# Turning a graph's adjacency in 32x32 blocks on VectorE instead of 128x128 on TensorE

## The chip, the cores and the metric

One Trainium2 chip, one of its cores. The metric is the device time of one execution in microseconds (us), the median over runs.

## What is computed

A block of a graph network, two adjacency layers and a routed feed-forward layer behind them. N = 2048 nodes, D = 256 features, all in fp32; `adj` is a dense 2048x2048 matrix (16.8 MB), not symmetric in its values.

```python
def gnn(x, adj, W1, b1, W3, b3, Wf, bf):        # x is layer-normed
    h = relu(adj @ (x @ W1) + b1)
    h = relu(adj @ (h @ W3) + b3)
    return tanh(h @ Wf + bf)
x = x + gnn(layernorm(x), adj, ...)
# 8 experts, each token takes the best 2 of layernorm(x) @ gate_w, softmax over the two
x = x + sum over experts e of (silu(xn @ W1[e]) * (xn @ W3[e])) @ W2[e] * comb[:, e]
```

## The kernel before

P = 128 partitions, NT = 16 tiles of 128 nodes, CT = 4 tiles to a block row of CW = 512 nodes, NC = 4 block rows, S1 = 64 blocks to a layer. fp32 products are made of three: every operand is split into a part `hi`, rounded to the matmul's type fp32r, and the rest `lo`; a product is hi*hi + hi*lo + lo*hi.

The kernel is one program for each engine, with every order written out by hand and semaphores between them. The main loop `for s in range(2 * S1)` runs on TensorE, ScalarE and VectorE over the same 128 blocks: layer, block row `c` (512 output nodes) and `jb` (128 nodes to be summed over). `product(s)` (L1415) takes Z tile `jb` (hi and lo) as stationary and the 128x512 block of the transposed adjacency (hi and lo, from `ring`, three slots deep) as moving operand: six matmuls of 512 columns, into the two banks of `acc`, summed over the 16 blocks of a block row.

The adjacency lies in SBUF as `adj_s`, 16 tiles of [128, 2048] fp32, the whole of it. In layer 1 each block is transposed on the way:

- TensorE, `transpose_block(s + 2)` (L1400): four 128x128 transposes into one of the two banks `tp`, two blocks ahead of the product.
- ScalarE, `hi_of_block` (L596): copies that bank into the ring's hi part (L606) and also back over the same place of `adj_s` (L607), so that layer 2 finds the adjacency transposed.
- VectorE, `lo_of_block` (L917): lo = adj_s - hi, into the ring (L926).

In layer 2 ScalarE makes the hi part out of `adj_s` (L609), VectorE the lo part.

Beside this, in block row 0 of layer 1, x is normed by groups of four tiles on VectorE (`x_norm`, L891; two statistics parts and a scaling part), each tile is transposed (`x_T`) and multiplied by W1 (`z1_rows`, L1388) on TensorE, and split into the hi and lo part of Z on ScalarE and VectorE (`x_T_lo` L906, `z1_lo` L912). VectorE also splits the bias `bf` (L1120 to L1124) and W3 (L1170) there. In block rows 1 to 3, and in block row 0 of layer 2, the block row before is finished: `hidden1` on ScalarE (relu and bias, at jb 1 and 2, four activations), `h_lo` on VectorE (jb 3), `z2_rows` on TensorE (L1440, jb 4 and 5: four tiles of h @ W3), `z2_out` on VectorE (L939, jb 5 and 6: bank to SBUF). In block row 3, `z_hi` on ScalarE and `z_lo` on VectorE split twelve of these tiles for layer 2.

SyncE issues all loads in order: x group 0 (512 KB), W1, the first four tiles of the adjacency in two halves of columns (512 KB each, rows of 4 KB), an x group after each half, then a tile of 1 MB (rows of 8 KB) at a time, at most two in flight; before tile 14 it waits for the last z1, as `x_in` lies over tiles 14 and 15. Layer 2 is followed by the routing, the experts' weights (split as above) and the experts' products; the change leaves those parts as they are.

Of the kernel before, what the change touches and what calls it, by code (L numbers as in the profile page):

```python
# [14 lines left out]
def gnn_and_routed_ffn(nc, x, adj, W1, b1, W3, b3, Wf, bf, gate_w, EW1, EW2, EW3, out):  # L15
# [19 lines left out]
    HW = 512  # L35
    RING = 3
# [13 lines left out]
    with ctx:  # L50
# [126 lines left out]
        tp = [bank[4], bank[5]]  # L177
# [30 lines left out]
        s_adj0 = [sem(f"s_adj_row{t}") for t in range(CT)]  # L208
        s_adj = [sem("s_adj_even"), sem("s_adj_odd")]
# [79 lines left out]

        def expert_load(sp, e, n):  # L290
# [53 lines left out]
        def _(sp):  # L344
            xv = x.rearrange("(t p) d -> p t d", p=P)
            adj_rows = adj.rearrange("(t p) n -> t p n", p=P)
            def x_load(g):
                sp.dma_start(x_in[:, CT * g:CT * (g + 1), :], xv[:, CT * g:CT * (g + 1), :]).then_inc(s_x[g], 16)
# [7 lines left out]
            for half in range(2):  # L356
                cols = slice(half * N // 2, (half + 1) * N // 2)
                for t in range(CT):
                    if half == 1:
                        sp.wait_ge(s_adj0[t], 16)  # L360
                    sp.dma_start(adj_s[:, t, cols], adj_rows[t, :, cols]).then_inc(s_adj0[t], 16)
                x_load(half + 1)

            for t in range(CT, NT):
                if t < CT + 2:
                    sp.wait_ge(s_adj0[t - CT], 32)
                else:
                    sp.wait_ge(s_adj[t % 2], 16 * ((t - CT) // 2))
                if t == CT + 1:
                    x_load(3)  # L370
                if t == CT + NC:
# [207 lines left out]
        def _(act):  # L579
# [16 lines left out]
            def hi_of_block(s):  # L596

                layer, c, jb = s // S1, s % S1 // NT, s % NT
                blk = adj_s[:, CT * c:CT * (c + 1), jb * P:(jb + 1) * P]
                dst = ring[:, s % RING, 0, :].rearrange("p (i n) -> p i n", i=CT)  # L600
                if s >= RING:
                    act.wait_ge(s_mm, s - RING + 1)
                if layer == 0:
                    act.wait_ge(s_tp, s + 1)
                    src = tp[s % 2][:, :].rearrange("p (i n) -> p i n", i=CT)
                    nc.scalar.copy(dst, src).then_inc(s_hi, 1)  # L606
                    nc.scalar.copy(blk, src).then_inc(s_adjT, 1)  # L607
                else:
                    nc.scalar.copy(dst, blk).then_inc(s_hi, 1)  # L609

            def hidden1(c, f):
# [8 lines left out]
                for out_f in (hTs[:, 0, f, :], hTf[:, 1, f, :]):  # L620
                    last = nc.scalar.activation(out_f, acc[c % 2][f][:, :], ACT.Relu, bias=bT[:, 0, f:f + 1])
                last.then_inc(s_h1, 1)

            def hidden2(c):
# [9 lines left out]
                last.then_inc(s_h2, 1)  # L634

# [230 lines left out]
        def _(dve):  # L866
# [50 lines left out]
            def lo_of_block(s):  # L917
                layer, c, jb = s // S1, s % S1 // NT, s % NT
                if layer == 0:
                    dve.wait_ge(s_adjT, s + 1)  # L920
                else:
                    dve.wait_ge(s_hi, s + 1)
                hi = ring[:, s % RING, 0, :].bitcast(F32).rearrange("p (i n) -> p i n", i=CT)
                lo = ring[:, s % RING, 1, :].rearrange("p (i n) -> p i n", i=CT)
                src = adj_s[:, CT * c:CT * (c + 1), jb * P:(jb + 1) * P]
                nc.vector.tensor_tensor(lo, src, hi, ALU.subtract).then_inc(s_lo, 1)  # L926
# [226 lines left out]
            for s in range(2 * S1):
                layer, c, jb = s // S1, s % S1 // NT, s % NT
                if s == S1:
                    dve.wait_ge(s_adjT, S1)
                lo_of_block(s)
                if s == 0:
# [14 lines left out]
                if NT <= s < S1 + NT:  # L1173
# [200 lines left out]
        def _(pe):  # L1374
# [25 lines left out]
            def transpose_block(s):  # L1400
                c, jb = s // NT, s % NT
                if c == 0 and jb % (NT // 2) == 0:
                    for t in range(CT):
                        pe.wait_ge(s_adj0[t], 16 * (jb // (NT // 2) + 1))
                if c >= 1 and jb == 0:
                    for par in range(2):
                        pe.wait_ge(s_adj[par], 16 * (CT * c // 2))
                if s >= 2:
# [356 lines left out]
```

## Time and profile before

| | us |
|---|---|
| median of 3 runs | 667.93 |
| the runs | 666.84, 667.93, 889.08 |
| the profiled execution, its own time | 665.48 |
| its span in the profile | 663.4 |

| engine | busy us | share of the span |
|---|---|---|
| PE (TensorE matmul) | 612.1 | 92% |
| PEld (TensorE weight load, beside PE) | 519.3 | 78% |
| DVE (VectorE) | 340.9 | 51% |
| ACT (ScalarE) | 312.9 | 47% |
| POOL (GpSimd) | 146.6 | 22% |

The profile is one execution, and its times are us from the span's start unless marked ns. L12 is line 12 of the kernel before. A line is where an instruction was written; `out<-in` names its tiles. The chain is the work that ended last, followed back step by step to what released it. The granted clock (PEclk) is a share of TensorE's full speed.

### The profile page before, as it was taken

Reading aid. Unit: us, or ns where it says so; the run is one execution under the profiler, and the core shown is the slowest. Engines: PE = TensorE matmul, PEld = TensorE weight load, DVE = VectorE, ACT = ScalarE, POOL = GpSimd, SP = SyncE. Lnnn points to the kernel's source line nnn. Section 1 sums busy time; section 2 is a strip of 40 time slices with the busy share of each in tenths; the row PEclk is TensorE's granted clock in tenths of the full one; section 3 lists DMA queues with packets and bytes.
Section 4 is the critical chain, followed back from the end, with each engine's and each line's share of the span. In section 5 each row is a group of like instructions: output and inputs, shape, how many; then the busy total and the mean of one; then the engine's idle time right before and its main releaser. Section 6 shows DMA issues by size and latency. Waiting matters only on the chain.

```text
span 663.4 us, 11473 instructions
## 1 busy us (share of the span) xinstructions
PE 612.1 (92%) x3472; PEld 519.3 (78%) x3473; DVE 340.9 (51%) x752; ACT 312.9 (47%) x589; POOL 146.6 (22%) x143
## 2 busy tenths in 40 slices
PE   3999999999999989989888999999999999999970
PEld 3888888887868666768776898888888888888860
DVE  4875444464555775645744333337333736377620
ACT  2667474765545474355522332345234526356520
POOL 3000000000000505036445222331333134223222
PEclk9999999999999999999989999999999999999985
DMA  8993000020002763422163111216211715376312
GB/s 306 377 381 151 1 0 1 1 96 0 1 32 64 166 184 102 131 65 44 13 205 82 18 27 33 34 24 213 32 32 19 218 32 150 87 216 165 79 30 33
DMA packets 35315, 63.74 MB, mean 96 GB/s; under 512 B 5018, under 2 KB 27164, under 8 KB 33724
## 3 DMA queue, kind: packets, MB, share of 16 engines
q1 hardware_dynamic: 26620, 52.32, 23.6%
q0 software_dynamic: 8224, 10.53, 9.5%
q8 instruction: 22, 0.36, 0.2%
q10 hardware_dynamic: 432, 0.39, 0.2%
q14 instruction: 17, 0.14, 0.1%
HBM read 54.02 MB, written 10.26 MB: 97 GB/s over the span
## 4 chain that ended last, share of the span: by engine, by line
PE 84%; DVE 5%; ACT 4%; issue 3%; DMA 1%; another core or an unknown queue 1%; POOL 0%; POOLq 0%; ACTq 0%; DVEq 0%
PE bank L1566 42%; PE bank L1435 8%; PE bank L1437 8%; PE bank L1436 8%; PE bank L1411 4%; PE bank L1613 4%; PE bank L1462 3%; PE bank L1396 2%; PE bank L1448 2%; PE bank L1559 1%; DVE ring L926 1%; PE bank L1486 1%; PE bank L1460 1%; DVE ew L1258 1%; PE bank L1637 1%
## 5 line engine op out<-in xcount | busy, mean ns | idle before, releaser
L1566 PE MATMUL bank<-ew,xeT 128*128 128x512 f32 x840 | 203.8, 397 | 4.0 <-DVE ew L1258 2.1
L1566 PEld LDWEIGHTS bank<-ew,xeT 128*128 128x128 f32 x840 | 155.8, 189 | 36.2 <-issue 4.1
L926 DVE TENSOR_TENSOR ring<-adj_s,ring 128x512 fp32r<-128x512 f32 x128 | 87.5, 688 | 77.8 <-ACT adj_s L607 42.3
L1435 PE MATMUL bank<-ring,Z 128*128 128x512 f32 x256 | 110.0, 430 | 6.3 <-DVE ring L926 4.7
L1566 PE MATMUL bank<-ew,heT 128*128 128x256 f32 x840 | 110.6, 289 | 4.7 <-issue 2.3
L1566 PEld LDWEIGHTS bank<-ew,heT 128*128 128x128 f32 x840 | 104.3, 194 | 6.2 <-issue 6.0
L1437 PE MATMUL bank<-ring,Z 128*128 128x512 f32 x256 | 100.9, 394 | 0.0
L1436 PE MATMUL bank<-ring,Z 128*128 128x512 f32 x256 | 100.2, 391 | 0.0
L523 POOL DMA_INDIRECT out<-y_st,idx_st x29 | 45.5, 1570 | 190.7 <-ACT y_st L759 168.8
L490 POOL DMA_INDIRECT slot_rows<-val,route x32 | 34.8, 1087 | 218.6 <-issue 217.7
L765 ACT ACTIVATE sil<-bank 128x512 f32<-128x512 f32 x58 | 34.7, 599 | 86.1 <-PE bank L1566 86.1
L1269 DVE TENSOR_TENSOR heT<-bank,heT 128x512 fp32r<-128x512 f32 x58 | 37.3, 685 | 64.9 <-ACT heT L769 64.7
L1264 DVE TENSOR_TENSOR he<-sil,bank 128x512 f32<-128x512 f32 x58 | 39.3, 686 | 48.5 <-ACT sil L765 47.8
L1435 PEld LDWEIGHTS bank<-ring,Z 128*128 128x128 f32 x256 | 48.2, 188 | 20.4 <-DVE ring L926 10.5
L1437 PEld LDWEIGHTS bank<-ring,Z 128*128 128x128 f32 x256 | 48.0, 188 | 11.1
L1258 DVE TENSOR_TENSOR ew<-w_raw,ew 128x2048 fp32r<-128x2048 f32 x21 | 48.4, 2304 | 13.5 <-ACT ew L727 11.8
L1436 PEld LDWEIGHTS bank<-ring,Z 128*128 128x128 f32 x256 | 48.4, 189 | 6.8
L606 ACT CAST ring<-bank 128x512 fp32r<-128x512 f32 x64 | 38.1, 596 | 29.7 <-PE bank L1411 29.5
L507 POOL DMA_INDIRECT xg<-ffn_in_rows,idx x39 | 44.5, 1142 | 21.1 <-issue 11.3
L609 ACT CAST ring<-adj_s 128x512 fp32r<-128x512 f32 x64 | 38.5, 622 | 22.4 <-PE bank L1437 22.4
L727 ACT CAST ew<-w_raw 128x2048 fp32r<-128x2048 f32 x21 | 40.2, 1914 | 5.7 <-issue 5.7
L758 ACT COPY idx_st<-idx 128x1 int32 (+1 forms) x29 | 5.6, 192 | 72.8 <-PE bank L1566 72.8
(183 smaller groups left out, 653.4 us busy)
## 6 DMA issues: line engine op xcount, KB each, us to landing
w_raw<-in_L_ffn_W SPq DMA_DIRECT2D x24, 1024.0 KB, 5.6
adj_s<-in_adj SPq DMA_DIRECT2D x12, 1024.0 KB, 6.3
adj_s<-in_adj SPq DMA_DIRECT2D x8, 512.0 KB, 6.9
x_in<-in_x SPq DMA_DIRECT2D x4, 512.0 KB, 7.9
x_res<-in_x SPq DMA_DIRECT2D x4, 512.0 KB, 3.6
out<-x SPq DMA_DIRECT2D x4, 512.0 KB, 3.4
ffn_in_rows<-x_res SPq DMA_DIRECT2D x4, 512.0 KB
xg<-ffn_in_rows,idx POOLq DMA_INDIRECT x39
```

Of the source, the lines that this page charges most:

```text
L507: nc.gpsimd.indirect_dma_start(out=xg[:, j % SLOTS_XG, :], out_offset=None, in_=table[:, :], in_offset=bass.IndirectOffsetOnAxis(ap=idx[:, ...
L523: nc.gpsimd.indirect_dma_start(out=out[:, :], out_offset=bass.IndirectOffsetOnAxis(ap=rows, axis=0), in_=y_st[:, t % YR, :], in_offset=Non ...
L606: nc.scalar.copy(dst, src).then_inc(s_hi, 1)
L609: nc.scalar.copy(dst, blk).then_inc(s_hi, 1)
L727: nc.scalar.copy(ew_part(buf, n, 0), raw_part(n)).then_inc(s_whi, 1)
L926: nc.vector.tensor_tensor(lo, src, hi, ALU.subtract).then_inc(s_lo, 1)
L1258: nc.vector.tensor_tensor(ew_part(buf, n, 1), raw_part(n), ew_part(buf, n, 0).bitcast(F32), ALU.subtract).then_inc(s_ew, 1)
L1264: nc.vector.tensor_tensor(he[:, h * HW:(h + 1) * HW], sil[:, h, :], up_p[2 + h][:, :], ALU.mult).then_inc(s_he, 1)
L1435: nc.tensor.matmul(a, zh, hi, start=(jb == 0), stop=False)
L1436: nc.tensor.matmul(a, zh, lo, start=False, stop=False)
L1437: last = nc.tensor.matmul(a, zl, hi, start=False, stop=(jb == NT - 1))
L1566: last = nc.tensor.matmul(out_ap, stat[:, sl, k, :], w_at(k, wl), start=(k == k0 and sl == wl == 0), stop=(k == k1 - 1 and sl == 1))
```

## The change

Nodes that are summed over are put in another order, in which a block of 128 of them can be transposed by 32x32 blocks. In the column range of 512 nodes k, a node is numbered 128 q + 32 b + j (q and b from 0 to 3, j from 0 to 31). Partition 32 q + j of block b holds that node: four runs of 32 nodes that lie 128 apart.

- The adjacency's tile n is now (block row c = n / 4, column range k = n % 4), 1 MB, loaded by four DMAs, one for each q, into 32 partitions: partition 32 q + i holds, for r = 0 to 15, 128 columns (512 bytes) of row 512 c + 32 r + i. Loads of tiles 0 to 3 go out at once, each of the others waits for the one four before it; the wait for the last z1 stands before tile 12.
- VectorE turns 512 columns of a tile in place by one instruction `transpose` of 32x32 blocks (`turn(p)`, 64 in all, four to a tile). A block's data lie in runs of 32 within the tile (`block_of`), sixteen of them 512 bytes apart. Turns 0 to 5 come before lo part 0, turn s + 6 right behind lo part s.
- TensorE's transposes, their banks and semaphores go. ScalarE makes the hi part straight from `adj_s` in both layers, once four turns of its tile are done.
- x is loaded in the same order of nodes (four DMAs of 128 KB to a group), and `hidden1` writes hT in that order, so that Z has it in both layers.
- `z2_out` moves from VectorE to ScalarE, at the same jb.

```diff
+        def block_of(c, jb):
+            return adj_s[:, CT * c + jb // CT, :].rearrange("p (r b j) -> p r b j", b=CT, j=SQ)[:, :, jb % CT, :]
+        def ring_part(s, lo):
+            return ring[:, s % RING, lo, :].rearrange("p (r j) -> p r j", j=SQ)
# SyncE
+            x_nodes = x.rearrange("(g q b j) d -> g q j b d", g=NC, q=CT, b=CT)
+            adj_quads = adj.rearrange("(c r i) (k q m) -> c k q i r m", c=NC, i=SQ, k=NC, q=CT)
             def x_load(g):
-                sp.dma_start(x_in[:, CT * g:CT * (g + 1), :], xv[:, CT * g:CT * (g + 1), :]).then_inc(s_x[g], 16)
+                for q in range(CT):
+                    sp.dma_start(x_in[SQ * q:SQ * (q + 1), CT * g:CT * (g + 1), :], x_nodes[g, q]).then_inc(s_x[g], 16)
+            def adj_load(n):
+                c, k = n // NC, n % NC
+                if n >= NC:
+                    sp.wait_ge(s_adj[n % NC], QUADS * c)
+                for q in range(CT):
+                    rows = adj_s[SQ * q:SQ * (q + 1), n, :].rearrange("p (r m) -> p r m", m=P)
+                    sp.dma_start(rows, adj_quads[c, k, q]).then_inc(s_adj[n % NC], 16)
+            for n in range(NC):
+                adj_load(n)
+                if n + 1 < NC:
+                    x_load(n + 1)
+            for n in range(NC, NC * NC):
...
-                if t == NT - 2:
+                if n == NC * (NC - 1):
                     sp.wait_ge(s_zp, NT)
-                sp.dma_start(adj_s[:, t, :], adj_rows[t, :, :]).then_inc(s_adj[t % 2], 16)
+                adj_load(n)
# ScalarE, hi_of_block
                 if layer == 0:
-                    act.wait_ge(s_tp, s + 1)
-                    src = tp[s % 2][:, :].rearrange("p (i n) -> p i n", i=CT)
-                    nc.scalar.copy(dst, src).then_inc(s_hi, 1)
-                    nc.scalar.copy(blk, src).then_inc(s_adjT, 1)
-                else:
-                    nc.scalar.copy(dst, blk).then_inc(s_hi, 1)
+                    act.wait_ge(s_turn, CT * (s // CT + 1))
+                nc.scalar.copy(ring_part(s, 0), block_of(c, jb)).then_inc(s_hi, 1)
# ScalarE, main loop
+                if NT <= s < S1 + NT and jb in (5, 6):
+                    z2_out(CT * (s // NT - 1) + 2 * jb - 10)
+                    z2_out(CT * (s // NT - 1) + 2 * jb - 9)
# VectorE
+            def turn(p):
+                n = p // CT
+                dve.wait_ge(s_adj[n % NC], QUADS * (n // NC + 1))
+                v = adj_s[:, n, CW * (p % CT):CW * (p % CT + 1)]
+                nc.vector.transpose(v, v).then_inc(s_turn, 1)
+            turn(0)
             x_T_lo(0)
+            turn(1)
             x_T_lo(1)
+            turn(2)
+            turn(3)
             z1_lo(0)
+            for p in range(CT, AHEAD_TURN):
+                turn(p)
             for s in range(2 * S1):
                 lo_of_block(s)
+                if s + AHEAD_TURN < S1:
+                    turn(s + AHEAD_TURN)
# TensorE
-            def transpose_block(s):
...
-                for i in range(CT):
-                    last = nc.tensor.transpose(tp[s % 2][:, i * P:(i + 1) * P],
-                                               adj_s[:, CT * c + i, jb * P:(jb + 1) * P], ident[:, :])
-                last.then_inc(s_tp, 1)
```

## Rows read from the trace of the kernel before

**Rows 1.** The page's chain that ended last, shares of the span by line

```profile
PE bank L1566 42%; PE bank L1435 8%; PE bank L1437 8%; PE bank L1436 8%; PE bank L1411 4%; PE bank L1613 4%; PE bank L1462 3%; PE bank L1396 2%; PE bank L1448 2%; PE bank L1559 1%; DVE ring L926 1%; PE bank L1486 1%; PE bank L1460 1%; DVE ew L1258 1%; PE bank L1637 1%
```

**Rows 2.** Stretches: length, busy PE, PEld, DVE, ACT, POOL (instructions), PEclk, DMA share, GB/s

```profile
0.00:10.00 10.00, 0.20 (x1) 0.24 (x3) 4.66 (x17) 1.50 (x3) 6.05 (x31) 1.00 0.77 240
16.86:57.45 40.59, 40.59 (x264) 35.84 (x261) 32.28 (x91) 26.24 (x63) 0.00 (x0) 1.00 0.85 321
57.45:154.47 97.02, 97.02 (x551) 82.22 (x551) 46.57 (x77) 62.74 (x121) 0.00 (x0) 1.00 0.09 37
```

**Rows 3.** The chain in order of time: start us, us, what

```profile
35.32 0.72 PE bank L1396 x6
...
38.09 0.71 PE bank L1396 x6
...
74.67 0.44 PE bank L1411 x4
...
76.50 0.44 PE bank L1411 x4
```

**Rows 4.** Instruction groups of ScalarE, 0 to 200 us: xcount | busy, mean ns

```profile
L607 ACT COPY adj_s<-bank 128x512 f32<-128x512 f32 x64 | 38.6, 603 | 0.0
...
L609 ACT CAST ring<-adj_s 128x512 fp32r<-128x512 f32 x27 | 16.3, 622 | 13.0 <-PE bank L1437 13.0
L640 ACT CAST Z<-z 128x256 fp32r<-128x256 f32 x16 | 6.7, 416 | 3.3 <-PE bank L1437 2.7 <-DVE z L941 0.6
```

**Rows 5.** Timeline of VectorE, the two splits in block row 0

```profile
47.89 0.20 DVE L1120 TENSOR_SCALAR one_rows<-iota 2x128 fp32r<-2x128 f32 x1
...
49.17 0.67 DVE L926 TENSOR_TENSOR ring<-adj_s,ring 128x512 fp32r<-128x512 f32 x1
...
53.42 0.42 DVE L1170 CAST W3s<-Wg 128x512 fp32r<-128x512 f32 x1
...
54.48 0.68 DVE L926 TENSOR_TENSOR ring<-adj_s,ring 128x512 fp32r<-128x512 f32 x1
```

**Rows 6.** Timeline, layer 2's start: start us, us, engine, line, what

```profile
154.47 0.39 PE L1435 MATMUL bank<-ring,Z 128*128 128x512 f32 x1
...
155.83 0.39 PE L1435 MATMUL bank<-ring,Z 128*128 128x512 f32 x1
...
158.76 1.22 DVE L936 TENSOR_TENSOR hTs<-hTf,hTs 128x1024 fp32r<-128x1024 f32 x1
...
159.90 1.29 DVE L926 TENSOR_TENSOR ring<-adj_s,ring 128x512 fp32r<-128x512 f32 x2
...
162.13 1.59 PE L1448 MATMUL bank<-W3s,hTs 128*128 128x256 f32 x12
```

**Rows 7.** Timeline of VectorE, one norm in block row 0

```profile
38.07 0.75 DVE L877 BATCH_NORM_STATS2 stats<-x_in 128x6 f32<-128x256 f32 x2
38.85 0.38 DVE L883 BATCH_NORM_AGGREGATE mv<-stats 128x2 f32<-128x6 f32 x4
...
39.34 0.42 DVE L909 TENSOR_TENSOR xTs<-bank,xTs 128x256 fp32r<-128x256 f32 x1
...
40.23 0.69 DVE L926 TENSOR_TENSOR ring<-adj_s,ring 128x512 fp32r<-128x512 f32 x1
...
41.05 1.38 DVE L902 TENSOR_SCALAR x_in<-x_in,mv,rstd 128x256 f32<-128x256 f32 x4
42.34 0.42 DVE L909 TENSOR_TENSOR xTs<-bank,xTs 128x256 fp32r<-128x256 f32 x1
42.68 0.41 DVE L914 TENSOR_TENSOR Z<-bank,Z 128x256 fp32r<-128x256 f32 x1
43.01 0.68 DVE L926 TENSOR_TENSOR ring<-adj_s,ring 128x512 fp32r<-128x512 f32 x1
```

**Rows 8.** Timeline, the first product

```profile
16.86 0.48 PE L1435 MATMUL bank<-ring,Z 128*128 128x512 f32 x1
```

**Rows 9.** DMA queue from 184 to 200 us, packets of 1 KB alone: share of 16 engines

```profile
q1 hardware_dynamic: 528, 0.52, 9.6%
```

More of the change, by code:

```diff
@@ L35, in gnn_and_routed_ffn @@
     HW = 512
+    SQ = 32
+    QUADS = 16 * CT
+    AHEAD_TURN = 6
     RING = 3
@@ L207, in gnn_and_routed_ffn @@
         s_w = sem("s_weights_in")
-        s_adj0 = [sem(f"s_adj_row{t}") for t in range(CT)]
-        s_adj = [sem("s_adj_even"), sem("s_adj_odd")]
+        s_adj = [sem(f"s_adj_quarter{n}") for n in range(NC)]
         s_pool = sem("s_pool_own")
@@ L288, in static, with by_block @@
             return isinstance(v, int)
+        def block_of(c, jb):
+            return adj_s[:, CT * c + jb // CT, :].rearrange("p (r b j) -> p r b j", b=CT, j=SQ)[:, :, jb % CT, :]
+        def ring_part(s, lo):
+            return ring[:, s % RING, lo, :].rearrange("p (r j) -> p r j", j=SQ)
+        def by_block(v):
+            return v.rearrange("p (b q j) -> p q b j", b=CT, q=CT)
         def expert_load(sp, e, n):
@@ L354, in _ @@
             weight_load(0, W1, s_w1)
[L356 to L366, printed above, removed]
-                else:
[L368 to L371, printed above, removed]
+            for n in range(NC):
[3 more added lines that the diff above has]
+            for n in range(NC, NC * NC):
+                if n == 2 * NC:
                     weight_load(1, W3, s_w)
@@ L620, in hidden1 @@
                 for out_f in (hTs[:, 0, f, :], hTf[:, 1, f, :]):
-                    last = nc.scalar.activation(out_f, acc[c % 2][f][:, :], ACT.Relu, bias=bT[:, 0, f:f + 1])
+                    last = nc.scalar.activation(by_block(out_f), acc[c % 2][f][:, :].rearrange(
+                        "p (q b j) -> p q b j", q=CT, b=CT), ACT.Relu, bias=bT[:, 0, f:f + 1])
                 last.then_inc(s_h1, 1)
@@ L634, in hidden2, with z2_out @@
                 last.then_inc(s_h2, 1)
+            def z2_out(t):
+                act.wait_ge(s_z2p, t + 1)
+                nc.scalar.copy(z2[:, t, :], sm[t % 2][:, 0:D]).then_inc(s_z2, 1)
             def z_hi(t):
@@ L893, in x_norm @@
                 if part < 2:
-                    dve.wait_ge(s_x[g], 16)
+                    dve.wait_ge(s_x[g], QUADS)
                     stats_of(lambda i: x_in[:, CT * g + i, :], (2 * part, 2 * part + 1))
@@ L918, in lo_of_block @@
                 layer, c, jb = s // S1, s % S1 // NT, s % NT
[L919 to L926, printed above, removed]
+                dve.wait_ge(s_hi, s + 1)
+                nc.vector.tensor_tensor(ring_part(s, 1), block_of(c, jb), ring_part(s, 0).bitcast(F32),
+                                        ALU.subtract).then_inc(s_lo, 1)
             def z_lo(t):
@@ L1176, in _ @@
                         h_lo(before)
-                    if jb in (5, 6):
-                        z2_out(CT * before + 2 * jb - 10)
-                        z2_out(CT * before + 2 * jb - 9)
                 if layer == 0 and c == NC - 1 and 2 <= jb < NT - CT + 2:
@@ L1398, in z1_rows @@
                 last.then_inc(s_zp, 1)
-            def transpose_block(s):
[L1401 to L1408, printed above, removed]
-                    pe.wait_ge(s_adjT, s - 1)
-                for i in range(CT):
-                    last = nc.tensor.transpose(tp[s % 2][:, i * P:(i + 1) * P],
-                                               adj_s[:, CT * c + i, jb * P:(jb + 1) * P], ident[:, :])
-                last.then_inc(s_tp, 1)
             def product(s):
```

19 lines of the change are left out of this document (1 added, 18 removed).

## The prediction

> **What bounds the kernel now.** I read the page first, then the stretches, then the chain, then the two timelines that the change reaches. The chain's shares by line say that TensorE sets the end almost everywhere and that the transposes of L1411 hold 4% of it, some 29 us [rows 1]. The stretches say where: the adjacency's first layer runs from the first product at 16.86 us to 154.47 us, in two parts. Block row 0 (16 blocks) takes 40.6 us with VectorE busy 32.3 us of it; block rows 1 to 3 take 97.0 us with VectorE busy 46.6 us and ScalarE 62.7 us. TensorE is busy in all of both, at a granted clock of 1.00 [rows 2]. The chain gives the step from block to block: 2.77 us in block row 0 (35.32 to 38.09) and 1.83 us after it (74.67 to 76.50), of which four transposes are 0.44 us [rows 3]. So the removal is worth at most 64 x 0.44 = 28 us, and the question is what VectorE and the loads make of it.
>
> **What is removed.** 256 transposes on TensorE, and in layer 1 one of ScalarE's two copies of each block, 64 of 603 ns [rows 4]. ScalarE was not the bound, so the copies give nothing by themselves, but ScalarE gets room.
>
> **What is added: the price of one turn.** There are 64 turns of 128x512 fp32, in place. The trace has no transpose on VectorE. From below, a one-input CAST of 512 elements takes 0.42 us [rows 5], about 0.34 us where another instruction follows at once. From the middle, a two-input instruction of 512 takes 0.69 us, and 0.60 us where the next follows at once (two in 1.29 us) [rows 6]. From above, two passes over the data would be 1.2 us. I take 0.65 us per turn in a full queue: the middle row and a little, since a 32x32 block must be read whole before it can be written. 0.34 and 1.2 are kept for the range. In Vector Engine (DVE) Microarchitecture Reference, section 3.8, the Trainium skill says that a transpose is pipelined at one element per cycle and lane; by that a turn costs what the two-input row shows, 0.60, and the sum would come out about 1 us lower. No trace shows it yet.
>
> **Block row 0.** VectorE's work in it, by distances between starts [rows 5 to 7]: 16 lo parts and 16 turns, 16 x (0.60 + 0.65) = 20.0 us; 14 lo parts of xT and 15 of z1 at 0.34 us = 9.9; three norms, each two pairs of statistics of 0.78 (38.07 to 38.85), aggregation 0.49, reciprocal and scaling 1.51 (40.23 to 42.34, less the lo part's 0.60), 3.56 x 3 = 10.7; the bias split 1.28 and W3's split 1.06. Sum 42.9 us. TensorE needs 40.6 - 16 x 0.44 = 33.6 us. So VectorE becomes the bound here. It can't be full all the time: in the blocks without a norm (every fourth, and the last ones) its 1.93 us wait for TensorE's 2.77 - 0.44 = 2.33 us, 0.4 us each, some six times. 42.9 + 2.4 = 45.3 us, against 40.6: **+4.7 us**. With the turn at 0.34 it would be about 40 (-0.6), at 1.2 about 53 (+12.4, with half the idle time).
>
> **Block rows 1 to 3.** Here VectorE has 1.25 us of work for a block. A product alone takes 1.36 us (154.47 to 155.83) [rows 6], against 1.83 - 0.44 = 1.39 now, so TensorE stays just ahead as the bound. Floor: 97.0 - 46 x 0.44 (two blocks of the 48 have none now) - 48 x 0.03 = 75.3 us. What the transposes hid now shows: at the start of each block row ScalarE makes hT from the previous row's sums, and VectorE subtracts h_lo. Layer 2's first block row already does this without transposes: five products from 154.47 to 162.13, 7.66 us instead of 6.80, so 0.86 us of stall [rows 6]. The turn that now stands between the lo part and h_lo (1.22 us, with two lo parts right behind it [rows 6]) puts 0.65 on that. z2_out, moved from VectorE to ScalarE (0.42 us each [rows 4]), stands before the copy of a block that TensorE wants 1.36 us later: copy 0.42, hi part 0.62 [rows 4], lo part 0.69 come to 1.73, some 0.4 of stall. 0.86 + 0.65 + 0.4 = 1.9 us for each row, 5.7 for three. In block row 3, z_lo (0.34) makes VectorE's step 1.59 against 1.36 for eight blocks; most of 1.8 us goes into the ring's lead, and I count 1. 75.3 + 5.7 + 1 = 82.0 us: **-15.0 us**. With a turn of 1.2 us VectorE is the bound: 48 x 0.60 + 42 turns x 1.2 + 3 x 1.14 + 12 x 0.34 = 86.7, with waits about 89, -8 us. With 0.34, about 78, -19.
>
> **The start and the loads.** The adjacency now comes in pieces of 512 bytes, where whole rows of 8 KB and halves of 4 KB were read, and each megabyte is four DMAs of 32 partitions. SyncE issues 64 + 16 DMAs for them where it issued 20 + 4. The first product (16.86 us [rows 8]) now waits for lo part 0, that for turns 4 and 5, and those for the second quarter: x group, W1, quarter, x group, quarter, 3.4 MB. A packet of 1 KB costs 0.096 x 16 x 16 us / 528 = 47 ns of an engine, 350 GB/s for sixteen [rows 9]. A packet of 512 bytes costs between half of that and all of it: 350 to 175 GB/s. I take 240. Counted from 1.5 us: 1.3 MB at 350 (3.7 us) and 2.1 MB at 240 (8.8 us) end at 14.0 us, and I allow 1 us to landing; two turns 1.3, lo part 0.7: 17.0. The four issues of x in place of one start the norms some 0.5 us later, and turns 0 to 3 stand between the two xT lo parts and z1's; I book 1.5 us in all, **+1.5 us** (-0.5 to +3.5). The stretch's mean of 240 GB/s over the first 10 us [rows 2] is of the same size. Later quarters are due every 11 us in block row 0 and every 6 to 7 us after it; 1.05 MB in 6.6 us is 160 GB/s, and the early ones run ahead, so nothing is late above some 130 GB/s.
>
> The rule that speaks against this is in SBUF — State Buffer, Door 1: by the Trainium skill, 32 partitions reach 8 of the 16 ports on the DMA side, which halves the 436 GB/s that it states (an estimate from that page); every adjacency load of the trace fills 128 partitions, so no row shows it. By that rule the two quarters come at 218 GB/s, the second lands 0.9 us later, and the forecast would be 660 in place of 659.
>
> **Layer 2 and behind.** z2_out on ScalarE costs 0.4 once more: **+0.4**. hi and lo parts read runs of 32 elements with a gap in place of runs of 128; I cost that at nothing: in layer 2 hi part and lo part take 0.62 and 0.69 us on two engines, each under the product's 1.36 that hides them, and the ring lets them run ahead. Without that cover, 0.1 us more on both would be 64 x 0.2 = 13 us. Everything behind keeps its order and its distances.
>
> **Sum.** +1.5 + 4.7 - 15.0 + 0.4 = -8.4 us. The profiled execution took 665.5 us (span 663.4), so 657.1 of its kind. The median of the runs shown is 2.4 us higher, 667.9, which gives 659.5; I say 659.
>
> **Rivals.**
> *The turn is cheap* (0.34 us, like the CAST). For it: it has one input [rows 5]. Against it: a transpose can't write while its block is incomplete. +0.9 - 0.6 - 19 + 0.2 = -18.5: 649.
> *The turn costs two passes* (1.2 us). For it: four-byte elements may be moved in halves. Against it: every VectorE instruction of the rows that streams 256 or 512 fp32 elements takes one pass or less. Start 1.5 + 1.1, then +12.4 - 8 + 0.4 = +7.4: 675, still within 2%.
> *The turn costs four passes* (2.2 us): the side of slower. VectorE is the bound of the whole layer. Start +4.6, block row 0 42.9 + 16 x 1.55 + 1 = 68.7 (+28), block rows 1 to 3 28.8 + 92.4 + 7.5 = 128.7 (+32): 732. It decides from about 1.3 us a turn: beyond 1.2, each 0.1 us more costs 60 x 0.1 = 6 us.
> *The loads bound the layer.* If 512-byte pieces out of rows 8 KB apart came at 100 GB/s, 16.8 MB take 168 us, and with the rest the last quarter lands near 182 us, so the layer ends near 190 in place of 154: +35, 703. Against it is the 1 KB row's rate [rows 9]; for it, only that no row has such short pieces. Break-even is near 126 GB/s.
> *VectorE's queue is not as smooth*: turns late by a block in block rows 1 to 3 would make 1.5 to 1.6 us a step out of 1.36; +8 us, 667, no change.
>
> **Chances.** Forecast (turn 0.5 to 0.8 us, loads in time) 0.57, own range 653 to 665; cheap turn 0.12; unsmooth queue 0.08; two passes 0.10; four passes 0.06; loads 0.07. Faster by over 2% is below 654.6, slower above 681.3 (about what a measurement of this kernel can tell from no change). Faster: 0.12 and a quarter of the forecast, 0.26. Slower: 0.06 + 0.07 and a third of two passes, 0.16. Same: 0.58. The range takes in the cheap turn and the two passes: 647 to 677.
>
> **What would show it.** Right: a transpose row near 0.7 us; first product at 17 to 19 us; block row 0 in 44 to 47 us with VectorE busy over 95% and TensorE waiting for the ring's lo part; a step of 1.36 to 1.40 us in block rows 1 to 3 with stalls only at their starts; layer 1 ending near 145. Wrong: turns over 1 us, turns that wait for a DMA after the start, or a granted clock below 1.00 in block row 0, where TensorE would be busy only 33.6 of 45 us. The largest single doubt is the turn's price.

## The result, and the profile after

| | before | after |
|---|---|---|
| median of 11 runs | 666.36 us | 663.34 us (662.35 to 665.10) |
| ratio | 1 | 0.9953, 95% interval 0.9938 to 0.9969 |
| profiled execution | 665.48 us, span 663.4 | 665.10 us, span 663.0 |

The change gains 3.0 us, 0.5%. It is real and small. The forecast was 8.4 us. The time lies in the range (647 to 677) and 4 us above the 659; but the gain was forecast almost three times too large. The larger part of the miss is one step that the prediction left out, the smaller part its term for the start.

The page of the changed kernel: busy time by engine, parts of the 40 slices (16.6 us each), the queue of the loads, the chain, and the group of the turns.

```profile
PE 593.3 (89%) x3216; PEld 495.8 (75%) x3217; DVE 370.4 (56%) x800; ACT 287.1 (43%) x541; POOL 147.6 (22%) x143
...
GB/s 198 224 227 201 219 145 0 1 95 1 1 32 65 144 210 101 128 63 49 10 224 63 21 22 33 34 27 210 32 32 24 214 32 150 87 221 166 78 25 33
...
q1 hardware_dynamic: 57724, 52.32, 32.5%
...
PE bank L1563 42%; PE bank L1436 7%; PE bank L1438 6%; PE bank L1437 6%; SPq L373 5%; PE bank L1610 4%; PE bank L1463 3%; DVE ring L935 2%; PE bank L1449 2%; SPq L364 2%; ACT ring L618 1%; DMA gw<-in_L_ffn_gate_w 1%; PE bank L1556 1%; PE bank L1487 1%; PE bank L1461 1%
...
L954 DVE STREAM_TRANSPOSE adj_s<-adj_s 128x512 f32<-128x512 f32 x64 | 44.7, 701 | 3.6 <-DMA adj_s<-in_adj 3.6
```

Against [rows 1], the transposes' 4% are gone from the chain. New in it are 5% and 2% on SyncE's queue (the loads of the adjacency, L373, and of x, L364) and 1% on the load of `gw`. The fifteen lines of the chain of before hold no load. The slices say how fast they come: 198 to 227 GB/s for as long as there is something to load.

The stretches of the first layer, for [rows 2] (length, busy PE, PEld, DVE, ACT, POOL, granted clock, DMA share, GB/s):

```profile
20.89:71.73 50.84, 43.22 (x207) 34.76 (x208) 42.13 (x111) 19.08 (x46) 0.00 (x0) 0.93 1.21 217
71.73:98.48 26.75, 25.77 (x122) 20.59 (x121) 21.87 (x35) 13.21 (x24) 0.00 (x0) 1.00 1.00 182
98.48:125.23 26.75, 25.75 (x122) 20.59 (x121) 21.21 (x34) 13.21 (x24) 0.00 (x0) 1.00 0.00 1
125.23:153.43 28.20, 26.27 (x122) 20.34 (x121) 21.52 (x39) 16.70 (x36) 0.00 (x0) 1.00 0.17 57
```

The first product starts at 20.89 us, where it started at 16.86 [rows 8]. Block row 0 takes 50.8 us and block rows 1 to 3 take 26.75 + 26.75 + 28.20 = 81.7 us.

Before comparing these with before, an error of my reading has to be put right. I took 57.45 us of [rows 2] as the end of block row 0. It is not: one more product follows there, and block row 1 starts at 59.20. The kernel before again, its timeline:

```profile
59.04 0.69 ACT L621 ACTIVATE hTs<-bank,bT 128x512 fp32r<-128x512 f32 x1 [0.42 <-PE bank L1437]
...
59.20 0.47 PE L1435 MATMUL bank<-ring,Z 128*128 128x512 f32 x1
```

and its two stretches cut at the right place:

```profile
16.86:59.20 42.34, 42.34 (x274) 37.27 (x271) 33.52 (x93) 27.57 (x66) 0.00 (x0) 1.00 0.86 326
59.20:154.47 95.27, 95.27 (x543) 80.78 (x541) 45.34 (x76) 61.41 (x118) 0.00 (x0) 1.00 0.08 30
```

| us | before | after | difference | forecast |
|---|---|---|---|---|
| first product | 16.86 | 20.89 | +4.0 | +1.5 |
| block row 0 | 42.3 | 50.8 | +8.5 | to 45.3, so +3.0 |
| block rows 1 to 3 | 95.3 | 81.7 | −13.6 | to 82.0, so −13.3 |
| layer 1 ends | 154.47 | 153.43 | −1.0 | −8.8 |

Eight microseconds are missing by the end of layer 1. (The profiled pair is 0.4 us apart and the medians 3.0, since the profiled run of after was the longest of its 11 and that of before lay under its median.) The timeline of VectorE shows where most of them lie (start us, us, instruction, in brackets the idle time before it and what ended it):

```profile
53.17 0.42 DVE L929 TENSOR_TENSOR Z<-bank,Z 128x256 fp32r<-128x256 f32 x1 [0.28 <-ACT Z L609]
59.10 0.21 DVE L1133 TENSOR_SCALAR one_rows<-iota 2x128 fp32r<-2x128 f32 x1 [5.51 <-DMA gw<-in_L_ffn_gate_w]
...
64.92 0.42 DVE L924 TENSOR_TENSOR xTs<-bank,xTs 128x256 fp32r<-128x256 f32 x1 [1.38 <-ACT xTs L604]
66.19 0.42 DVE L929 TENSOR_TENSOR Z<-bank,Z 128x256 fp32r<-128x256 f32 x1 [0.86 <-ACT Z L609]
```

VectorE comes to the bias split, which stands in its queue ahead of the lo part of the next block, and waits 5.5 us for the last of the small parameters. SyncE's queue shows why that one is late (start us, us taken to issue, count):

```profile
22.40 25.11 SPq L373 DMA_DIRECT2D adj_s<-in_adj  x20
47.54 1.59 SPq L376 DMA_DIRECT2D Wg<-in_L_gnn_W  x1
...
51.68 0.40 SPq L394 DMA_DIRECT2D gw<-in_L_ffn_gate_w  x1
52.12 28.75 SPq L373 DMA_DIRECT2D adj_s<-in_adj  x24
```

Twenty adjacency loads, tiles 3 to 7, stand ahead of the small ones. SyncE issues them only as fast as the loads ahead move, 5 tiles of 1.05 MB in 25.1 us, 209 GB/s. So `gw` is issued at 51.7 us and lands at 59.1. The kernel before has the small loads at the same place, ahead of the ninth tile, and issues `gw` 18.6 us sooner:

```profile
33.10 0.40 SPq L379 DMA_DIRECT2D gw<-in_L_ffn_gate_w  x1
```

Its bias split runs at 47.9 us [rows 5] and waits for nothing.

TensorE has nothing to do meanwhile, and pays once more. Its timeline:

```profile
61.12 0.80 PE L1436 MATMUL bank<-ring,Z 128*128 128x512 f32 x1 [6.08 <-DVE ring L935]
61.71 0.63 PE L1437 MATMUL bank<-ring,Z 128*128 128x512 f32 x1
62.14 0.63 PE L1438 MATMUL bank<-ring,Z 128*128 128x512 f32 x1
```

and the stretches behind the pause (columns as above):

```profile
60.00:64.00 4.00, 2.88 (x7) 2.20 (x8) 3.54 (x7) 0.00 (x0) 0.00 (x0) 0.53 1.20 213
64.00:68.00 4.00, 4.00 (x18) 3.59 (x17) 2.19 (x5) 1.26 (x3) 0.00 (x0) 0.61 1.22 216
```

After the pause of 6.1 us the matmuls stand 0.43 us apart, where 0.23 is usual, and the granted clock is 0.53 and 0.61, near the lower level of 1.2 GHz. That is why VectorE idles 1.38 and 0.86 us more at 64.9 and 66.2: it now waits, by way of ScalarE's copies, for TensorE. Wait and clock together are 5.51 + 1.38 + 0.86 us, some 7.8.

The start, on the timeline of all engines:

```profile
18.95 1.31 DVE L954 STREAM_TRANSPOSE adj_s<-adj_s 128x512 f32<-128x512 f32 x2 [3.18 <-DMA adj_s<-in_adj]
20.18 0.65 DVE L935 TENSOR_TENSOR ring<-adj_s,ring 128x512 fp32r<-128x512 f32 x1
20.75 0.70 DVE L954 STREAM_TRANSPOSE adj_s<-adj_s 128x512 f32<-128x512 f32 x1
20.89 0.79 PE L1436 MATMUL bank<-ring,Z 128*128 128x512 f32 x1 [4.27 <-DVE ring L935]
```

The turns of the second tile wait 3.2 us for its load, and the first lo part behind them waits too.

### The profile page after: what moved, and what is told of

Read it like the earlier page. It is cut to its first block, busy times and chain, and to the rows that moved or that the text cites. A ratio compares the mean times of both kernels' runs of the same rounds, so it can differ in the third digit from the quotient of the medians.

```text
span 663.0 us, 11008 instructions
## 1 busy us (share of the span) xinstructions
PE 593.3 (89%) x3216; PEld 495.8 (75%) x3217; DVE 370.4 (56%) x800; ACT 287.1 (43%) x541; POOL 147.6 (22%) x143
## 4 chain that ended last, share of the span: by engine, by line
PE 72%; SPq 7%; DVE 7%; ACT 5%; issue 4%; DMA 2%; POOL 0%; ACTq 0%; POOLq 0%; DVEq 0%
PE bank L1563 42%; PE bank L1436 7%; PE bank L1438 6%; PE bank L1437 6%; SPq L373 5%; PE bank L1610 4%; PE bank L1463 3%; DVE ring L935 2%; PE bank L1449 2%; SPq L364 2%; ACT ring L618 1%; DMA gw<-in_L_ffn_gate_w 1%; PE bank L1556 1%; PE bank L1487 1%; PE bank L1461 1%
## 5 line engine op out<-in xcount | busy, mean ns | idle before, releaser
L1436 PE MATMUL bank<-ring,Z 128*128 128x512 f32 x256 | 108.9, 425 | 21.0 <-DVE ring L935 20.9
L1563 PE MATMUL bank<-ew,heT 128*128 128x256 f32 x840 | 112.0, 291 | 4.7 <-DVE heT L1285 2.4
L618 ACT CAST ring<-adj_s 128x512 fp32r<-128x512 f32 x128 | 77.8, 622 | 31.8 <-PE bank L1438 31.6
L1436 PEld LDWEIGHTS bank<-ring,Z 128*128 128x128 f32 x256 | 49.0, 191 | 43.7 <-DVE ring L935 35.0
L1285 DVE TENSOR_TENSOR heT<-bank,heT 128x512 fp32r<-128x512 f32 x58 | 37.3, 685 | 64.9 <-ACT heT L784 64.7
L1280 DVE TENSOR_TENSOR he<-sil,bank 128x512 f32<-128x512 f32 x58 | 39.2, 685 | 48.4 <-ACT sil L780 47.9
L1438 PEld LDWEIGHTS bank<-ring,Z 128*128 128x128 f32 x256 | 48.9, 191 | 11.2
L1437 PEld LDWEIGHTS bank<-ring,Z 128*128 128x128 f32 x256 | 49.2, 192 | 7.8
L522 POOL DMA_INDIRECT xg<-ffn_in_rows,idx x39 | 44.4, 1139 | 20.6 <-issue 11.3
L954 DVE STREAM_TRANSPOSE adj_s<-adj_s 128x512 f32<-128x512 f32 x64 | 44.7, 701 | 3.6 <-DMA adj_s<-in_adj 3.6
```

The source lines that it names most:

```text
L522: nc.gpsimd.indirect_dma_start(out=xg[:, j % SLOTS_XG, :], out_offset=None, in_=table[:, :], in_offset=bass.IndirectOffsetOnAxis(ap=idx[:, ...
L618: nc.scalar.copy(ring_part(s, 0), block_of(c, jb)).then_inc(s_hi, 1)
L954: nc.vector.transpose(v, v).then_inc(s_turn, 1)
L1280: nc.vector.tensor_tensor(he[:, h * HW:(h + 1) * HW], sil[:, h, :], up_p[2 + h][:, :], ALU.mult).then_inc(s_he, 1)
L1436: nc.tensor.matmul(a, zh, hi, start=(jb == 0), stop=False)
L1437: nc.tensor.matmul(a, zh, lo, start=False, stop=False)
```

## The experiments

Each kernel is told by three kinds of number: its median, the start of the first product, and the distances between the starts of the hidden layer's first activations, one after each block row (rows 0, 1, 2, 3). The kernels before and after give 16.9; 42.2, 32.2, 32.2, 31.3 and 20.9; 51.0, 26.7, 26.7, 28.2. Ratios are to the kernel before, measured beside each kernel; they are not quotients of the medians given here and differ from them by up to 0.3%.

**early_w: the small loads ahead of the fifth tile, not the ninth.**

```diff
             for n in range(NC, NC * NC):
-                if n == 2 * NC:
+                if n == NC:
                     weight_load(1, W3, s_w)
```

> The changed kernel with the seven small loads (W3, Wf, the biases, the gate) issued ahead of adjacency tile 4 instead of tile 8, as many tiles behind the start as before the change in time. Theory A: the 6.1 us in which TensorE stood in block row 0 came only from VectorE's split of the bias, which waited 5.5 us for the last of these loads; the granted clock then fell to half for the next 5.7 us. Moved, both go: block row 0 takes 43 to 45 us in place of 50.8, and the time falls by about 7 us, to 656. Rival B: the loads are late as a whole (217 GB/s), and 0.55 MB put ahead of tile 4 makes a turn wait for a tile instead: block row 0 stays above 48 us, and less than 3 us are gained.

657.96 us, ratio 0.9846 (0.9803 to 0.9889). 20.8; 43.1, 26.8, 26.8, 28.2. Its stretch of block row 0:

```profile
20.80:63.70 42.90, 40.57 (x207) 32.59 (x208) 41.80 (x111) 19.08 (x46) 0.00 (x0) 0.94 1.21 224
```

and its SyncE queue:

```profile
22.41 3.52 SPq L373 DMA_DIRECT2D adj_s<-in_adj  x4
25.96 2.04 SPq L376 DMA_DIRECT2D Wg<-in_L_gnn_W  x1
...
30.51 0.40 SPq L394 DMA_DIRECT2D gw<-in_L_ffn_gate_w  x1
30.95 29.19 SPq L373 DMA_DIRECT2D adj_s<-in_adj  x25
```

`gw` is issued at 30.5 us, the wait for it is gone, and so is the slow stretch of TensorE behind it: block row 0 falls by 7.9 us, to 42.9, of which VectorE is busy 41.8. Nothing else moved. One line of the order of loads was worth 8 us of layer 1 and 5.4 us of the median. Layer 1 now ends some 9 us sooner than before. The forecast had 8.8, but by other parts: the start costs 2.5 us more than it said and block row 0 about as much less.

**early_w_2q: half of each tile from ScalarE's queue.** Is it one queue that is slow?

```diff
-                for q in range(CT):
+                for q in (0, 1):
...
+            def adj_half(n):
+                for q in (2, 3):
+                    rows = adj_s[SQ * q:SQ * (q + 1), n, :].rearrange("p (r m) -> p r m", m=P)
+                    act.dma_start(rows, adj_q[n // NC, n % NC, q]).then_inc(s_adj[n % NC], 16)
```

> As early_w, and half of every adjacency tile (partitions 64 to 127) is issued from ScalarE's queue, so that transfers into the two halves of the partitions can be in flight together. Theory P (32 partitions at a time are the limit on the loads): the rate in the first 30 us rises from 220 to 300 GB/s or more, the second tile lands some 4 us earlier, the first product starts at 17 to 18 us in place of 20.9 and the time falls by another 3 to 5 us. Rival S (the 512-byte pieces are the limit): the rate stays within 10% of 220 GB/s, the first product stays near 20 us, and the issues only take ScalarE's time: within 1.5 us of early_w, either way.

661.26 us, 0.9926 (0.9899 to 0.9953). 21.8; 47.2, 26.7, 26.7, 28.2. Early_w has 216, 227 and 233 GB/s in these three stretches:

```profile
20.00:24.00 4.00, 3.00 (x9) 2.29 (x9) 3.93 (x11) 1.24 (x4) 0.00 (x0) 1.00 1.18 215
24.00:28.00 4.00, 3.33 (x16) 2.41 (x14) 2.21 (x8) 0.00 (x0) 0.00 (x0) 1.00 1.20 241
28.00:32.00 4.00, 1.41 (x9) 1.13 (x10) 3.03 (x9) 1.68 (x6) 0.00 (x0) 0.99 1.18 277
```

So the rate rises at times, here to 277 GB/s, and is no higher at others. What it costs is plain. ScalarE issues its DMAs in its own order of work, and can stand still for it; here two of them hold it for 6.1 us (timeline of ScalarE and its queue):

```profile
22.52 6.13 ACTq L600 DMA_DIRECT2D adj_s<-in_adj  x2
28.70 0.20 ACT L606 ACTIVATE std<-mv 128x4 f32<-128x4 f32 x1 [5.08 <-issue]
```

The norm behind it is late (x's load too: 9.3 us of waiting, where 4.8 was usual), and block row 0 takes 4.2 us more. On the rate the run stays inconclusive, since two things changed together: who issues, and what is under way at one time.

**pieces_128p and rows_32p: is it the 512-byte pieces, or the 32 partitions?** The two were changed one at a time. Both have the small loads at their late place again, as the changed kernel has, so each also tests whether the rate makes the wait.

```diff
pieces_128p: one DMA a tile, 512-byte pieces, 128 partitions
-                for q in range(CT):
-                    rows = adj_s[SQ * q:SQ * (q + 1), n, :].rearrange("p (r m) -> p r m", m=P)
-                    sp.dma_start(rows, adj_quads[c, k, q]).then_inc(s_adj[n % NC], 16)
+                rows = adj_s[:, n, :].rearrange("p (r m) -> p r m", m=P)
+                sp.dma_start(rows, adj_flat[n]).then_inc(s_adj[n % NC], 64)
rows_32p: four DMAs a tile, whole rows of 8 KB, 32 partitions each
+                    sp.dma_start(adj_s[SQ * q:SQ * (q + 1), n, :], adj_rows[n, SQ * q:SQ * (q + 1), :]).then_inc(s_adj[n % NC], 16)
```

> The changed kernel with each adjacency tile as one DMA of 1 MB into all 128 partitions, still in 512-byte pieces. The pieces are not those that the products need, so the output is not the reference's; only the loads' rate is read. Theory P (32 partitions at a time are the limit): 300 GB/s or more while the queue is full. Rival S (pieces of 512 bytes are the limit): 210 to 230 GB/s, as in the changed kernel.

> The changed kernel with each adjacency tile as four DMAs of 32 partitions, but whole rows of 8 KB (the natural rows, so the output is not the reference's; only the loads' rate is read). Theory P: stays at 210 to 230 GB/s. Rival S: 350 GB/s or more, as in the kernel before, and the first product at about 17.5 us.

One execution each: 667.53 and 678.11 us. Both load other values, and the routing behind depends on values, so only layer 1 is compared. pieces_128p: 20.5; 43.0, 26.7, 26.7, 28.2. rows_32p: 20.5; 49.1, 26.8, 26.8, 28.2. Stretches with the adjacency under way, of pieces_128p:

```profile
48.00:52.00 4.00, 3.56 (x22) 2.86 (x22) 4.00 (x10) 1.55 (x4) 0.00 (x0) 1.00 1.13 309
52.00:56.00 4.00, 3.53 (x22) 2.89 (x21) 3.64 (x12) 2.24 (x6) 0.00 (x0) 1.00 1.18 292
56.00:60.00 4.00, 3.87 (x24) 3.23 (x22) 3.67 (x9) 1.36 (x4) 0.00 (x0) 1.00 1.19 290
```

of rows_32p:

```profile
28.00:32.00 4.00, 4.00 (x24) 3.35 (x24) 3.96 (x10) 2.07 (x6) 0.00 (x0) 1.00 1.02 225
...
60.00:64.00 4.00, 4.00 (x16) 3.36 (x15) 2.07 (x5) 0.60 (x2) 0.00 (x0) 0.57 1.01 227
64.00:68.00 4.00, 3.52 (x18) 2.62 (x17) 3.79 (x8) 2.08 (x5) 0.00 (x0) 1.00 1.03 229
```

and of the kernel before (128 partitions, whole or half rows):

```profile
36.00:40.00 4.00, 4.00 (x27) 3.52 (x26) 3.34 (x13) 2.88 (x7) 0.00 (x0) 1.00 1.00 422
44.00:48.00 4.00, 4.00 (x28) 3.60 (x28) 2.42 (x6) 2.62 (x8) 0.00 (x0) 1.00 1.01 418
```

| GB/s | rows of 4 or 8 KB | pieces of 512 B |
|---|---|---|
| 128 partitions a DMA | 418 to 422 | 290 to 309 |
| 32 partitions a DMA | 225 to 229 | 210 to 220 (early_w, 44 to 68 us) |

The stretches are ones with the adjacency and little else under way. Where x's groups, the small loads or ScalarE's writes to DRAM run beside it, between 20 and 60 us, the rates spread wider: 218 to 337 GB/s in pieces_128p, 188 to 263 in rows_32p.

Short pieces alone cost a quarter and more of the rate. 32 partitions alone cost almost half, and then the pieces add little. One thing is not separated: rows_32p also has four DMAs of 256 KB where the kernel before has one of 1 MB, so its loss is that of 32 partitions and small DMAs together.

The wait goes with the rate. With pieces_128p VectorE never waits for `gw` although it stands late in the order (issued at 44.4 us), and block row 0 is as short as early_w's. With rows_32p `gw` is issued at 44.5 us, as early, but then stands behind slower loads, and the wait is there (waits from 40 to 75 us: in total, times, longest):

```profile
DVE one_rows L1134 <- DMA gw<-in_L_ffn_gate_w: 4.0, 1, 4.0
```

**no_turn: early_w without its 64 turns.** What does a turn cost where it stands?

```diff
-                v = adj_s[:, n, CW * (p % CT):CW * (p % CT + 1)]
-                nc.vector.transpose(v, v).then_inc(s_turn, 1)
+                dve.sem_inc(s_turn, 1)
```

> As early_w, with all 64 turns left out (the adjacency is then not transposed, so the output is not the reference's); the waits for the tiles stay. What it gains on early_w is what the turns cost where they stand. By the prediction's sums: block row 0 falls from 42.9 us to what TensorE needs, 34 to 36 us, and the three later block rows from 26.8 to about 26.0 us each (only the turn ahead of h_lo shows, 0.65 us): together 9 to 12 us, about 647. Rival: VectorE was never the bound and the turns lie in idle time: less than 3 us.

658.07 us, 0.988 (0.9863 to 0.9898); here too only layer 1 is compared. 19.4; 38.9, 26.15, 26.15, 27.1. The start is 1.4 us sooner, block row 0 4.2 us shorter, and block rows 1 and 2 are 0.6 us shorter each. In block row 0, 16 turns of 0.63 would have been 10 us. More than half of it isn't to be had, since the next limit is close. It is TensorE (columns as above):

```profile
19.40:58.30 38.90, 37.92 (x207) 31.86 (x208) 33.95 (x95) 18.90 (x46) 0.00 (x0) 0.96 1.21 223
```

TensorE is busy 37.9 of the 38.9 us, its slow stretch at the start included; 34 to 36 had been expected. VectorE waits for a tile 0.3 us in all, so the loads don't bound this block row.

In block rows 1 and 2, 32 turns cost 1.2 us altogether: they stand beside the matmuls, as forecast.

**hlo_first: at a block row's start, h_lo ahead of the turn.** Is the 0.6 us the turn's place in VectorE's queue?

```diff
                 lo_of_block(s)
+                if NT <= s < S1 + NT and jb == 3:
+                    h_lo(s // NT - 1)
                 if s + AHEAD_TURN < S1:
                     turn(s + AHEAD_TURN)
...
-                if NT <= s < S1 + NT:
-                    before = s // NT - 1
-                    if jb == 3:
-                        h_lo(before)
```

> As early_w, with h_lo ahead of the turn at jb 3 instead of behind it. The prediction put 0.65 us of stall in each of the three later block rows on this turn. If so: 1.5 to 2 us less than early_w, 656, and the longest wait of a product for its lo part in those rows falls from about 1.1 to 0.5 us. Rival: the turn only moves behind h_lo and delays the next lo part by as much: within 0.5 us of early_w.

657.37 us, 0.9875 (0.9855 to 0.9895). 21.0; 43.0, 26.8, 26.8, 28.2: no change. In front of h_lo the turn delays what hT is made of; behind it, it delays the next lo part, for which TensorE waits as well. The waits of the products for their lo parts from 64 to 145 us are alike, 3.9 us in 7 waits with either order. So the order of these two is not what makes no_turn's 0.6 us.

**z2_dve: z2_out back from ScalarE to VectorE.**

```diff
-            def z2_out(t):
-                act.wait_ge(s_z2p, t + 1)
-                nc.scalar.copy(z2[:, t, :], sm[t % 2][:, 0:D]).then_inc(s_z2, 1)
...
+            def z2_out(t):
+                dve.wait_ge(s_z2p, t + 1)
+                nc.vector.tensor_copy(z2[:, t, :], sm[t % 2][:, 0:D]).then_inc(s_z2, 1)
...
```

The calls move with it, at the same jb.

> As early_w, with z2_out back on VectorE as in the kernel before. The prediction put 0.4 us of stall in each of four block rows on its place on ScalarE. If so and if VectorE has room there: 1 to 1.6 us less than early_w. Rival: VectorE is as full (1.3 of 1.36 us a block) and the copy costs there what it saves on ScalarE: within 1 us of early_w, or up to 2 us more.

653.06 us, 0.9795 (0.9769 to 0.9822). 21.4; 43.05, 26.15, 26.15, 27.7: 0.6 us off each block row (0.5 off the last), where the forecast had booked 0.4 for the move. Layer 2's first block row gives 0.7 more, and the four come to 2.4. The median is 4.9 us under early_w's. That is of two small samples (four executions each, 651.4 to 655.2 and 654.5 to 658.4 us), and the two profiled ones are 3.2 us apart; what lies beyond the 2.4 is in no stage that this move touches and is not well resolved.

**tile1_first: the second tile ahead of the second group of x.**

```diff
-            for n in range(NC):
+            adj_load(0)
+            for n in range(1, NC):
                 adj_load(n)
-                if n + 1 < NC:
-                    x_load(n + 1)
+                x_load(n)
```

> As early_w, with adjacency tile 1 issued ahead of x group 1. The first product waits for tile 1 (turns 4 and 5 stand before lo part 0); 0.5 MB less ahead of it at 220 GB/s is 2.4 us: first product at 18.5 us instead of 20.8. If block row 0 is bound by VectorE's sum from there on, the time falls by 2 us or more, as TensorE's pause also gets shorter. Rival: the norm of x group 1, which is wanted right behind block 0, then waits for the same bytes: within 0.7 us of early_w.

656.21 us, 0.9848 (0.983 to 0.9865). 18.9; 44.1, 26.8, 26.8, 28.2. The start is 2.0 us sooner and block row 0 takes 1.1 us longer; the norms start later, which is argued as the cause and not tested. So the start was bound by the second tile's load, as its 3.2 us of waiting said. Layer 1 gains 0.8 us; its effect on the median is not resolved.

**best3: the three together** (early_w, z2_dve, tile1_first; no edit of its own).

> The changed kernel with three edits together: the small loads ahead of tile 4 (early_w), z2_out back on VectorE (z2_dve) and tile 1 ahead of x group 1 (tile1_first). If the three costs are separate, the layer's stages add: first product near 19 us, block row 0 about 44 us, later rows 26.2, 26.2 and 27.7 us, layer 1's end near 143 us, and a time of 651 to 653 us. Rival: the first and the third trade the same bytes of a saturated queue and only the better one counts: 654 or more.

653.18 us, the median of 6, 0.9784 (0.9759 to 0.981). 18.4; 43.1, 26.1, 26.1, 27.6. Layer 1 ends 3.1 us before z2_dve's, and the medians are equal. Where the 3 us go shows in the starts of ScalarE's weight casts in the part behind:

| start of a cast, us | before | after | early_w | z2_dve | best3 |
|---|---|---|---|---|---|
| one near 320 | 328.49 | 326.65 | 318.58 | 316.84 | 313.78 |
| the next | 445.44 | 444.64 | 437.91 | 434.59 | 433.06 |
| distance | 117.0 | 118.0 | 119.3 | 117.8 | 119.3 |

Up to 320 us best3 keeps its lead whole. In the next 117 to 119 us half of it goes, and this one stretch differs by 2.4 us between kernels that have the same instructions in it. It holds a part of why early_w's 8 us become 5.4 (its lead over the changed kernel goes from 8.1 to 6.7) and of z2_dve's extra 2.5 (its lead over early_w goes from 1.7 to 3.3). What sets the length of the stretch was not tried.

**best3_norm: the scaling of x's later groups on ScalarE,** to take 3.9 us off VectorE in block row 0.

```diff
+                    for i in range(CT):
+                        v = x_in[:, CT * g + i, :]
+                        last = nc.scalar.activation(v, v, ACT.Identity, bias=nmr[:, i:i + 1], scale=rstd[:, i:i + 1])
+                    last.then_inc(s_xn, 1)
```

> As best3, with the scaling of x groups 1 to 3 (four instructions of VectorE, 1.3 us a group) moved to ScalarE, which is busy 19 of 51 us in block row 0. Theory: in block row 0 VectorE's sum is the time (42.9 us by the prediction's rows, 43.0 measured in early_w), so taking 3 x 1.2 us out of it shortens the row by 3 to 3.6 us and the whole by about 3. Rival: the tiles at 220 GB/s bound the row just behind VectorE (without turns it took 38.9 us, waiting for tiles), so less than 1.5 us is gained.

655.52 us, 0.9826 (0.9801 to 0.985). 18.4; 45.8, 26.1, 26.2, 27.6. Block row 0 is 2.8 us longer. The four activations stand ahead of a block's hi part on ScalarE, and the lo part waits for it (waits from 18 to 62 us):

```profile
DVE ring L943 <- ACT ring L620: 6.0, 3, 2.1
```

best3 has no wait for a hi part in this stretch. ScalarE's room in it is an average: at the place it is not free.

**best3_0213: the quarters in the order 0, 2, 1, 3.** By the Trainium skill, SBUF — State Buffer, Door 1, partitions 32 apart share ports and partitions 64 apart don't. By that rule this order would let neighbours in the queue use different ports.

```diff
-                for q in range(CT):
+                for q in (0, 2, 1, 3):
```

> As best3, with the four DMAs of a tile in the order of quarters 0, 2, 1, 3, so that neighbours in the queue lie in different halves of the partitions. Theory P in its weak form (engines run far enough apart in one queue to fill both halves): the rate rises from 220 to over 250 GB/s. Rival: all sixteen run through one quarter together: 215 to 225 GB/s as before.

One execution, 652.53 us. 18.1; 43.0, 26.1, 26.1, 27.6. From 40 to 70 us, in three stretches of 10, the rate is 222, 221 and 225 GB/s where best3 has 211, 215 and 214: 3 to 5% more, and only the start is shorter, by 0.3 us. If the rule has an effect here by the order in the queue, it is small; one execution doesn't settle it.

## Why the prediction was wrong

**The turn: right.** A turn was priced at 0.65 us in a full queue. The group's mean is 0.70 us for one alone, and two starts lie 0.63 apart where the next follows at once:

```profile
39.01 0.70 DVE L954 STREAM_TRANSPOSE adj_s<-adj_s 128x512 f32<-128x512 f32 x1
39.64 0.38 DVE L924 TENSOR_TENSOR xTs<-bank,xTs 128x256 fp32r<-128x256 f32 x1
```

The two-input row of [rows 6] was the right neighbour. In Vector Engine (DVE) Microarchitecture Reference, section 3.8, the Trainium skill gives a transpose one element per cycle and lane; by that rule the prediction put it at the two-input row's 0.60, and the trace agrees within 0.03. The cheap turn, two passes and four passes fall by this row.

**Block row 0: the sum near, its stall missed.** VectorE's work was added up to 42.9 us and 2.4 of its own waiting put on top. early_w's block row takes 42.9 in all, VectorE busy 41.8 of it: the sum was 1.1 too high and the waiting 1.3, so that the row equals the sum alone is in part luck. In the changed kernel another stall came. The step that failed is the last one of "The start and the loads": "nothing is late above some 130 GB/s". It counted the adjacency's quarters only. The small loads between them in SyncE's order were not followed, W3, the biases and `gw`, which VectorE's bias split waits for, with the lo parts queued behind it. They kept their place ahead of the ninth tile, but the eight tiles ahead of them now come slower. At before's 326 GB/s they came in time; at 217 `gw` landed 5.5 us late, and TensorE's slow stretch after the pause cost some 2.2 more. early_w shows it from one side (the loads earlier, the same rate: block row 0 falls by 7.9), pieces_128p from the other (the same order, a higher rate: no wait), rows_32p brings the wait back. A granted clock below 1.00 in block row 0 had been named as a sign of error, and it was there (0.93); but early_w's row reads 0.94, from the slow stretch behind the start's pause, so the sign alone does not tell this pause from that one.

**The start: a term mis-sized.** +4.0 in place of +1.5. I took 240 GB/s for the quarters and had the second landed by 15.0 us; it landed at 18.95, in slices that moved 198 and 224 GB/s in all. From there to the product it is 1.94 us, and I had 2.0. So the miss is the load, 4.0 us late, of which the 1.4 us booked for x's issues and the turns, and not needed on this path, cover a part. The stretch to the landing:

```profile
1.50:18.95 17.45, 4.41 (x18) 3.78 (x18) 8.34 (x23) 3.66 (x9) 5.45 (x26) 1.00 1.10 220
```

It moved 220 GB/s throughout, also for x and W1, which I had taken at 350, though x's groups too now go into 32 partitions at a time. The 3.4 MB at 220 are 15.5 us where I had 12.5; the last 1.0 us is not attributed. Nearest was the estimate from Door 1 (the Trainium skill, SBUF — State Buffer), 218 GB/s by halving: rows_32p shows 225 to 229, and the changed kernel 217 over block row 0. I cited it, priced it at 0.9 us by its effect on the two quarters of the start alone, and did not ask what a queue held at 217 does to the small loads behind the large ones. The rival "the loads bound the layer" was right in kind, but asked only about the last quarter.

**Block rows 1 to 3: 82.0 forecast, 81.7 measured, with two errors that cancel.** The measured rows begin one block later than mine did. From the right 95.3 us the same working gives a floor of 95.3 − 46 x 0.44 − 48 x 0.03 = 73.6, 24.5 a row. So the stalls are 2.2, 2.2 and 3.7 us, where I had 1.9, 1.9 and 2.9. The first stall is where it was placed, at h_lo:

```profile
76.01 0.70 DVE L954 STREAM_TRANSPOSE adj_s<-adj_s 128x512 f32<-128x512 f32 x1
...
76.64 1.18 DVE L946 TENSOR_TENSOR hTs<-hTf,hTs 128x1024 fp32r<-128x1024 f32 x1
...
78.48 0.50 PE L1436 MATMUL bank<-ring,Z 128*128 128x512 f32 x1 [0.66 <-DVE ring L935]
```

Of its terms, the turn's 0.65 was 0.6 (no_turn), though not because it stands ahead of h_lo (hlo_first), and z2_out's 0.4 was 0.6 (z2_dve). Of the 0.3, 0.3 and 0.8 that were short, that is 0.2 each; the rest is not attributed.

**The account.** Layer 1 was to end 8.8 us sooner. The start's 2.5 more and block row 0's 5.5 more (7.8 of wait and clock, less the 2.4 by which 45.3 was above early_w's 42.9), less 0.3 in block rows 1 to 3, leave 1.1; 1.0 was measured. early_w takes the 7.8 back and ends layer 1 some 9 us sooner, at a median of 658.0. Behind layer 1 all was taken to keep its distances. It does within some 2 us in both directions, which is little beside 660 and much beside a gain of 3.

## What to carry to other kernels

When a change slows a queue down, follow that queue to its end. Here the small loads behind the large ones came late, not the large ones, and the one instruction that waited for them held everything behind it on its engine. Load into all 128 partitions at once where the layout allows it; if it must be 32, move whatever is needed soon ahead of the long row of loads. Here the transposes in 32x32 blocks were worth their price, and two edits of order and place (early_w and z2_dve) turned 0.5% into 2%.

## What the hardware showed that I had not expected

- DMAs into 32 partitions ran at 225 to 229 GB/s with whole rows of 8 KB, against 418 to 422 into 128 (with DMAs of 256 KB against 1 MB, which no run separates). With 512-byte pieces into 128 partitions it was 290 to 309.
- After TensorE's pause of 4.3 us at the start, its matmuls stood 0.43 us apart from 21.5 to 25.3 us although the granted clock of that stretch reads 1.00 in the changed kernel's rows (21 to 25 us); with the same spacing after a pause of 4.7 us early_w's rows read 0.50 (20 to 24 us). The spacing of the matmuls was the surer sign.
- Two DMA issues held ScalarE for 6.1 us while the loads ahead of them moved at 215 to 241 GB/s.
